# Causal mask as 64-row products beside the scores, the down product behind them, transposes together, gates by Tanh and a shorter quantisation

**Profile.** One profiled execution on the slowest core, in us unless ns is written; L12 is line 12 of the kernel. 1 busy time (PEld: TensorE's weight loads), 2 busy tenths in 40 slices (PEclk: granted clock), 3 DMA queues, 4 the chain that ended last, 5 costly groups with the idle time before them and its releaser, 6 DMA issues. The chain is left out here.

```text
span 702.6 us, 13556 instructions
## 1 busy us (share of the span) xinstructions
PE 612.2 (87%) x5225; PEld 339.5 (48%) x5225; DVE 549.0 (78%) x849; ACT 415.2 (59%) x708; POOL 381.2 (54%) x326
## 2 busy tenths in 40 slices
PE   3779899988899778999988898977988999999985
PEld 1336566655544435666665444533422444444332
DVE  6967999995664589999995258797888999966722
ACT  3767889986511248999896223442444655556762
POOL 5964999980130197999991234422117667552341
PEclk9989999999899979999999899997975999999999
DMA  5500000000010000000000000243110000000010
GB/s 170 135 3 1 2 2 2 1 2 1 1 45 1 0 0 1 3 1 3 1 2 2 0 1 0 60 121 91 40 53 3 2 1 3 3 1 2 3 48 16
DMA packets 17052, 14.59 MB, mean 21 GB/s; under 512 B 6067, under 2 KB 15069, under 8 KB 16989
## 3 DMA queue, kind: packets, MB, share of 16 engines
q1 hardware_dynamic: 16988, 13.73, 6.9%
HBM read 6.19 MB, written 1.05 MB: 10 GB/s over the span
## 5 line engine op out<-in xcount | busy, mean ns | idle before, releaser
L403 POOL TENSOR_TENSOR arena<-arena 128x512 f32<-128x512 f32 x64 | 107.7, 1704 | 43.0 <-ACT arena L646 24.4
L414 POOL TENSOR_TENSOR rn<-ss,mhalf 128x16 f32<-128x16 f32 x32 | 101.4, 3169 | 2.7
L752 ACT ACTIVATE arena<-pB 128x512 f32<-128x512 f32 x156 | 75.8, 527 | 41.0 <-PE pB L1621 40.6
L485 POOL TENSOR_SCALAR_AFFINE_SELECT arena<-arena 128x256 f32<-128x256 f32 (+1 forms) x96 | 46.6, 509 | 92.0 <-ACT arena L752 79.8
L427 POOL TENSOR_TENSOR rst<-var,mhalf 128x4 f32<-128x4 f32 x8 | 9.0, 1125 | 95.8 <-DVE var L971 95.8
L1195 DVE TENSOR_REDUCE nm<-pA 128x2 f32<-128x1024 f32 (+1 forms) x64 | 51.1, 817 | 8.3 <-PE pA L1601 8.0
L1641 PE MATMUL pE<-arena 128*9 128x256 f32 (+2 forms) x640 | 50.2, 391 | 3.6 <-DVE xs L1220 3.0
L1461 PE MATMUL pB<-identf,arena 128*128 128x128 f32 x256 | 34.8, 279 | 20.4 <-DVE arena L1008 20.4
L587 ACT ACTIVATE arena<-pC,b1e_sb 128x512 f32<-128x512 f32 (+1 forms) x24 | 16.4, 683 | 57.9 <-PE pC L1394 57.9
L1461 PEld LDWEIGHTS pB<-identf,arena 128*128 128x128 f32 x256 | 27.8, 141 | 46.1 <-DVE arena L1008 44.1
L1008 DVE TENSOR_TENSOR arena<-arena,rn 128x1024 f32<-128x1024 f32 x32 | 46.6, 1455 | 1.8 <-POOL rn L414 1.8
(11 more groups left out here) (232 smaller groups left out, 1524.4 us busy)
## 6 DMA issues: line engine op xcount, KB each, us to landing
arena<-arena SPq DMA_DIRECT2D x48, 128.0 KB, 2.6
arena<-wqkv SPq DMA_DIRECT2D x2, 768.0 KB, 4.4
x_tok<-x SPq DMA_DIRECT2D x4, 256.0 KB, 5.7
out<-lru_out SPq DMA_DIRECT2D x4, 256.0 KB, 2.4
arena<-w SPq DMA_DIRECT2D x2, 341.0 KB
rope_sb<-rope SPq DMA_DIRECT2D x1, 512.0 KB, 6.1
arena<-wo SPq DMA_DIRECT2D x2, 256.0 KB
arena<-w SPq DMA_DIRECT2D x4, 64.0 KB
```

Source lines behind the costliest of these rows:

```text
L403: pool.tensor_tensor(ropeA[:, v].rearrange("p (h d) -> p h d", h=HEADS), raw[:, g % 2, v].rearrange("p (h d) -> p h d", h=HEADS), table[:, ...
L414: pool.tensor_tensor(rn[:, g % 2, :], ss[:, g % 2, :], mhalf[:, :], ALU.pow).then_inc(s("rn_done"), 1)
L485: pool.affine_select(v, v, [[0, v.shape[1]], [1, P]], ALU.is_ge, zero, base=0, channel_multiplier=-1).then_inc(s("e_masked"), 1)
L752: act.activation(slot[:, a, lo:hi], pB[:, a, 0:hi - lo], ACT.Exp).then_inc(s("e_done"), 1)
```

**Timings so far.**

| what | value |
|---|---|
| median of 3 runs | 703.24 us (700.98 to 703.45) |
| profiled execution's own time | 704.35 us |
| its span in the trace | 702.6 us |
| mean granted TensorE clock | 0.947 |
| TensorE products busy | 612.2 us (87%) |
| TensorE weight loads busy | 339.5 us (48%) |
| VectorE busy | 549.0 us (78%) |
| ScalarE busy | 415.2 us (59%) |
| GpSimd busy | 381.2 us (54%) |

**Computes.**

```python
def _L0_attn_ref(x, Wa, Wx, ba, bx, Lam):          # a gated linear recurrence
    rt = sigmoid(einsum('bsd,hd->bsh', x, Wa) + ba)
    it = sigmoid(einsum('bsd,hd->bsh', x, Wx) + bx)
    log_a = -8.0 * softplus(-Lam) * rt
    a = exp(log_a)
    b = sqrt(1.0 - a * a) * (it * x)
    # h = a_t * h + b_t along the sequence
...
def _L0_ffn_ref(...):                              # two local transformer layers:
    # q, k, v with 8 heads of 64; l2norm and rotary on q and k; attention in windows of 64
    # (own and previous window); layer norm; gelu-gated product; residual sums
...
def _L1_attn_ref(x, wq, wk, wv, wo):               # 16 heads of 8
    scores = einsum('bhtc,bhkc->bhtk', q, k) * head_size ** -0.5
    scores = where(tril(ones((S, S))), scores, -inf)
    attn = softmax(scores, axis=-1)
    out = einsum('bhtk,bhkc->bhtc', attn, v)
    return einsum('bsv,dv->bsd', out, wo)
...
def fp4_quant_dequant(x):                          # blocks of 16 along the last axis
    scale = maximum(max(abs(xb), axis=-1, keepdims=True) / 6.0, 1e-12)
    xn = xb / scale
    idx = searchsorted(_MID, abs(xn))
    return _GRID[idx] * sign(xn) * scale
def _L1_ffn_ref(x, w_gate, w_up, w_down):
    gate, y = fp4_linear(x, w_gate), fp4_linear(x, w_up)
    h = silu(gate) * y                             # 352 channels
    return fp4_linear(h, w_down)                   # both sides quantised
...
xn = _layernorm(x)
x = x + _L0_attn_ref(xn, ...) + _L0_ffn_ref(xn, ...)
xn = _layernorm(x)
x = x + _L1_attn_ref(xn, ...) + _L1_ffn_ref(xn, ...)
```

**Change tried.**

- The causal mask of a step's scores is added by four products per phase in place of two. Each contracts 64 rows; two (one for each a) write the upper 64 query rows over all columns of the diagonal block, and two write the lower 64 query rows over its second half. They read a mask that repeats after 64 rows and an identity with 64 more columns.
- The down product stands behind the scores and masks of the third phase. It has no semaphore of its own any more: what waited for it waits for the phase.
- The three transposes of a hidden tile stand together ahead of the keys' scores of both a, in both halves of `pB`. TensorE waits for both exponentials of the second phase before them.
- The gates' Sigmoid is computed as Tanh of half the argument, with the factors carried into the decay and the inputs. The gates of batches 2 and 3 move from steps 0 and 1 to steps 1 to 4, and the probabilities of tile 0 are no longer held back behind gates.
- The quantisation's separate scaling of the reciprocal is folded into the product with it, and its scale is written for hidden values through another view of the same elements.

```diff
@@ -85,7 +85,7 @@
 
 
         identf = sb("identf", [P, P])
-        identb = sb("identb", [P, P], bf16)
+        identb = sb("identb", [P, P + 64], bf16)
         centre_sb = sb("centre_sb", [P, P])
         mean_col = sb("mean_col", [P, 1])
         rope_sb = sb("rope_sb", [P, 2, 2, TPB, DH])
...
@@ -94,7 +94,7 @@
         mask1_sb = sb("mask1_sb", [P, P], bf16)
         wa_sb = sb("wa_sb", [P, 2, D])
         lru_vec = sb("lru_vec", [P, 3])
-        lru_tmp = sb("lru_tmp", [P, 5])
+        lru_tmp = sb("lru_tmp", [P, 7])
         ln_gb = sb("ln_gb", [P, LAYERS, 2])
         b1_sb = sb("b1_sb", [P, LAYERS, 2, 3])
         b1e_sb = sb("b1e_sb", [P, LAYERS, 2, 3])
...
@@ -489,13 +489,15 @@
         @block.scalar
         def _(act):
             act.wait_ge(s("first_consts"), 64)
-            act.activation(identb[:, :], identf[:, :], ACT.Copy).then_inc(s("mask_bf"), 1)
+            act.activation(identb[:, 0:P], identf[:, :], ACT.Copy)
+            act.activation(identb[:, P:P + 64], identf[:, 0:64], ACT.Copy).then_inc(s("mask_bf"), 1)
 
             act.activation(lru_tmp[:, 0:1], lru_vec[:, 2:3], ACT.Abs).then_inc(s("lru_c"), 1)
             act.wait_ge(s("lru_c"), 1)
             act.activation(lru_tmp[:, 1:2], lru_tmp[:, 0:1], ACT.Exp, scale=-1.0).then_inc(s("lru_c"), 1)
             act.wait_ge(s("lru_c"), 2)
             act.activation(lru_tmp[:, 2:3], lru_tmp[:, 1:2], ACT.Ln, bias=1.0).then_inc(s("lru_c"), 1)
+            act.activation(lru_tmp[:, 5:7], lru_vec[:, 0:2], ACT.Copy, scale=0.5).then_inc(s("lru_c"), 1)
 
             def normalised_channels(b):
 
...
@@ -509,14 +511,16 @@
             def gate(b, n):
 
                 act.wait_ge(s("lru_ps"), 2 * b + n + 1)
-                act.activation((lru_a, lru_i)[n][b], gate_room(b, n), ACT.Sigmoid, bias=lru_vec[:, n:n + 1]).then_inc(s("lru_gates"), 1)
+                if (b, n) == (0, 0):
+                    act.wait_ge(s("lru_c"), 4)
+                act.activation((lru_a, lru_i)[n][b], gate_room(b, n), ACT.Tanh, scale=0.5, bias=lru_tmp[:, 5 + n:6 + n]).then_inc(s("lru_gates"), 1)
 
             def decays():
 
                 act.wait_ge(s("lru_c2"), 3)
                 act.wait_ge(s("lru_gates"), 2 * BATCH)
                 for b in range(BATCH):
-                    act.activation(lru_a[b], lru_a[b], ACT.Exp, scale=lru_tmp[:, 4:5]).then_inc(s("lru_exp"), 1)
+                    act.activation(lru_a[b], lru_a[b], ACT.Exp, scale=lru_tmp[:, 4:5], bias=lru_tmp[:, 4:5]).then_inc(s("lru_exp"), 1)
                 act.wait_ge(s("y_ps"), 1)
                 for b in range(BATCH):
                     act.wait_ge(s("lru_exp"), b + 1)
...
@@ -618,6 +622,8 @@
 
                         act.activation(vw0[0:WIN, c % 4, :, 0:DH], v_ps[0:WIN], ACT.Copy)
                         act.activation(vw0[WIN:P, (c + 1) % 4, :, 0:DH], v_ps[WIN:P], ACT.Copy).then_inc(s("v_copied"), 1)
+                        if 1 <= c <= 4:
+                            gate(2 + (c - 1) // 2, (c - 1) % 2)
 
                         act.wait_ge(s("qkT_ps"), c + 1)
                         if c == 0:
...
@@ -631,7 +637,7 @@
                             act.wait_ge(s("scored"), c)
 
                         act.activation(kT[:, (c + 1) % 2, :, 1, 0:WIN], k_ps[:, :, WIN:P], ACT.Copy).then_inc(s("k_kept"), 1)
-                    if 1 <= i <= NT and c != 1:
+                    if 1 <= i <= NT:
                         probabilities(c - 1)
                     if i + 2 < NT:
 
...
@@ -652,13 +658,7 @@
                         gate(1, 1)
                     if c == 0:
                         normalised_channels(2)
-                        gate(2, 0)
                         normalised_channels(3)
-                        gate(2, 1)
-                    if c == 1:
-                        gate(3, 0)
-                        gate(3, 1)
-                        probabilities(0)
                     if i >= 2:
 
                         e = c - 2
...
@@ -729,7 +729,7 @@
 
                 if a == 0:
                     if t >= 2:
-                        act.wait_ge(s("down_ps"), t - 1)
+                        act.wait_ge(s("m_ps"), 3 * (t + TILE_AT))
                     act.activation(hqT[:, t % 2, 0:2, :].rearrange("p k t -> p (k t)"), pB[:, 0, 256:512], ACT.Copy)
                 else:
                     act.activation(hqT[0:96, t % 2, 2, :], pB[0:96, 1, 256:384], ACT.Copy).then_inc(s("hqT_done"), 1)
...
@@ -829,7 +829,7 @@
             dve.wait_ge(s("lru_c2"), 1)
             dve.tensor_tensor(lru_tmp[:, 0:1], lru_tmp[:, 3:4], lru_tmp[:, 2:3], ALU.add).then_inc(s("lru_c2"), 1)
             dve.wait_ge(s("lru_c2"), 2)
-            dve.tensor_scalar(lru_tmp[:, 4:5], lru_tmp[:, 0:1], -C_LRU, None, ALU.mult).then_inc(s("lru_c2"), 1)
+            dve.tensor_scalar(lru_tmp[:, 4:5], lru_tmp[:, 0:1], -C_LRU / 2, None, ALU.mult).then_inc(s("lru_c2"), 1)
 
             dve.wait_ge(s("rope_loaded"), 16 * 7)
 
...
@@ -845,7 +845,7 @@
             def gated_inputs():
 
                 dve.wait_ge(s("lru_gates"), 2 * BATCH)
-                dve.tensor_tensor(lru_out[:, :], lru_out[:, :], xnT, ALU.mult).then_inc(s("lru_ix"), 1)
+                dve.scalar_tensor_tensor(lru_out[:, :], lru_out[:, :], 1.0, xnT, ALU.add, ALU.mult).then_inc(s("lru_ix"), 1)
 
             def squares_bounded():
 
...
@@ -861,7 +861,7 @@
                 dve.wait_ge(s("lru_ix"), 1)
                 for b in range(BATCH):
                     dve.wait_ge(s("lru_sqrt"), b + 1)
-                    dve.tensor_tensor(lru_i[b], lru_i[b], lru_u[:, b, :], ALU.mult).then_inc(s("lru_b"), 1)
+                    dve.scalar_tensor_tensor(lru_i[b], lru_i[b], 0.5, lru_u[:, b, :], ALU.mult, ALU.mult).then_inc(s("lru_b"), 1)
 
             def recurrence(b):
 
...
@@ -880,28 +880,27 @@
                     dve.tensor_reduce(qam[:, 0:nb], blocks(src), AX.X, ALU.max, apply_absolute_value=True).then_inc(s("q_amax"), 1)
                 if i == 1:
                     dve.wait_ge(s("q_amax"), n + 1)
-                    dve.tensor_scalar(sc, qam[:, 0:nb], 1.0 / 6.0, 1e-12, ALU.mult, ALU.max).then_inc(s("q_scaled"), 1)
+                    rows = 11 if kind == "hidden" else 1
+                    dve.tensor_scalar(sc.rearrange("p (a c) -> p a c", a=rows), qam[:, 0:nb].rearrange("p (c a) -> p c a", a=rows),
+                                      1.0 / 6.0, 1e-12, ALU.mult, ALU.max).then_inc(s("q_scaled"), 1)
                 if i == 2:
                     dve.wait_ge(s("q_scaled"), n + 1)
                     dve.reciprocal(qrc[:, 0:nb], sc).then_inc(s("q_recip"), 1)
                 if i == 3:
                     dve.wait_ge(s("q_recip"), n + 1)
-                    dve.tensor_scalar(qrc[:, 0:nb], qrc[:, 0:nb], 1.0 - 2.0 ** -23, None, ALU.mult).then_inc(s("q_shrunk"), 1)
+                    dve.scalar_tensor_tensor(blocks(v), qrc[:, 0:nb].unsqueeze(2).broadcast_to([P, nb, QB]), 1.0 - 2.0 ** -23,
+                                             blocks(src), ALU.mult, ALU.mult).then_inc(s("q_v"), 1)
                 if i == 4:
-                    dve.wait_ge(s("q_shrunk"), n + 1)
-                    dve.tensor_tensor(blocks(v), blocks(src), qrc[:, 0:nb].unsqueeze(2).broadcast_to([P, nb, QB]),
-                                      ALU.mult).then_inc(s("q_v"), 1)
-                if i == 5:
                     dve.wait_ge(s("q_v"), n + 1)
                     if n >= 1:
                         dve.wait_ge(s("q_sub"), n)
                     dve.tensor_scalar(c.bitcast(i32), v.bitcast(i32), EXP_MASK, None, ALU.bitwise_and).then_inc(s("q_e"), 1)
-                if i == 6:
+                if i == 5:
                     dve.wait_ge(s("q_e"), n + 1)
                     dve.tensor_scalar(c, c, 1.0, ROUND_MAGIC, ALU.max, ALU.mult).then_inc(s("q_c"), 1)
 
             def quant_a(kind, b, src):
-                for i in range(7):
+                for i in range(6):
                     quant_step(kind, b, src, i)
 
             def quant_b(kind, b):
...
@@ -1154,7 +1153,7 @@
                 if 0 <= u < UNITS:
                     if third == 0 and not late:
                         dve.wait_ge(s("up_mul"), 2 * u + 2)
-                    for j in ((0,), (1, 2, 3), ())[third] if not late else ((4,), (5,), (6,))[third]:
+                    for j in ((0,), (1, 2), ())[third] if not late else ((3,), (4,), (5,))[third]:
                         quant_step("hidden", u, q_hid[u], j)
 
             def last_tokens(k, i):
...
@@ -1172,10 +1171,10 @@
                     normalised(3)
                 if (k, i) == (1, 1):
                     dve.wait_ge(s("xqT_ps"), 2)
-                    for j in range(4):
+                    for j in range(3):
                         quant_step("tokens", 3, kept, j)
                 if (k, i) == (1, 2):
-                    for j in range(4, 7):
+                    for j in range(3, 6):
                         quant_step("tokens", 3, kept, j)
                 if (k, i) == (2, 2):
                     quant_b("tokens", 3)
...
```

(51 more changed lines are left out.)

**After the run.** Faster: a run takes 3.2% less time than it did.

The changed kernel took 680.95 us (median of 4 runs, 680.11 to 682.46), the kernel before beside it 703.35 us. The ratio is 0.968, with a 95% interval of 0.964 to 0.972: 22.4 us or 3.2% faster.

The account below looks back on a forecast made before the run. TensorE was taken to bound the kernel where layer 2's attention and feed-forward run side by side, with VectorE close behind. From 703.2 us, 11.5 in the loop and 5.7 at the start come off: 686 us, range 676 to 694.

Parts of the forecast that it names:

- products of one height share their start: Layer 1's loop on TensorE: each group of products of one height seems to pay about 0.1 us at its start.
- 0.6 to 0.7 us per step: Layer 1's loop: masks 0.3, down product 0.1 to 0.2, transposes about 0.25 us saved in each of 16 steps, about 10 us.
- forecast 1 to 2 us: Later steps of layer 1's loop, after the 16 steps: a further gain of 1 or 2 us.
- VectorE "won't stop it": Layer 1's loop: VectorE will not limit TensorE's gain, since a quantisation drops an instruction of 0.97 us every second step.
- the forecast had 11.5: Layer 1's loop: 11.5 us saved, from about 10 us in 16 steps and 1 or 2 us in later steps.
- 5.7 us at the start: Kernel's start: Tanh and Exp in one table and last gates spread over later steps give back 5 to 6 us.
- The strongest way to the other side: Tanh needs its own table, up to eight loads of 1.28 us, and transposes stall TensorE: 708 us; 0.03 for slower.

**Why the forecast of 686 us was right in direction and range, and 5 us short.**

**The main cause.** The change made the kernel 22.4 us faster (703.35 to 680.95 us) for three reasons. At the start of layer 0 the first probabilities no longer queue behind gates: with the gates still by Tanh but in their old places the kernel took 689.29 us, 8.3 us more. In layer 1's loop TensorE's products that contract the same number of rows (products of one height) now stand together: with the masks, the transposes and the down product all put back it took 690.97 us, 10.0 us more. And the shorter quantisation relieves VectorE: with it alone put back the median was 685.73 us, 4.8 us more. Times of whole kernels move by some 3 us here with the places where TensorE's clock falls, and the loop's gains depend on each other. The lengths of the stretches in the profiled executions, 22.0 us apart, are firmer: 8.4 us lie ahead of the loop, 10.2 us came with TensorE's edits once the quantisation was short, and 3.4 us with the short quantisation by itself.

**Right: products of one height share their start.** The forecast read from the chain of waits that a pair of 128-column masks costs 0.22 us and one of 256 columns 0.33, about 0.1 us more each than their columns take, and that this is paid when the height of the products changes. After the change the groups add 0.09 and 0.17 us. Fewer columns explain only a small part: a pair that runs side by side streams 192 columns for 256, and 384 for 512, which at full clock are 0.03 and 0.05 us less. The same shows at the down product, whose code is unchanged: it adds 0.86 us behind products on 64 rows and 0.72 us behind masks on 128. The Trainium skill (TensorEngine Tiling (Array Packing), Key Properties) says that changing the tiling mode drains TensorE, and that different tiles can work in parallel; by that rule masks on 64 rows behind 64-row scores pay no drain, and the trace agrees, with 0.09 us for 0.22.

**Nearly right in sum, the shares otherwise: 0.6 to 0.7 us per step.** In the loop's steps 13 to 24 the clock is full and a hidden tile is in work. There TensorE's edits took 7.1 us, 0.59 us per step (75.46 to 68.34 us with the quantisation short in both). The forecast's own terms add up to 0.65 to 0.75 us. Undone one by one there, the masks cost 1.6 us, the transposes 2.5 and the down product 2.3: 0.13, 0.21 and 0.19 us per step, where the forecast had 0.3 for the masks, 0.25 and 0.1 to 0.2. The masks were over-sized. Their saving in the third phase is given back, since the down product behind them then pays the change of height, and the other engines are close behind. In steps 25 to 30 the chain holds 0.4 us less of masks, and a step became 0.21 us shorter (29.15 to 27.92 us in six steps, forecast 1 to 2 us).

**Wrong: VectorE "won't stop it" and the quantisation is worth nothing by itself.** The forecast gave the shorter quantisation no term, because TensorE was busy for 30.00 of 30 us from 560 to 590 us. That holds from step 13 on: there, with TensorE's work as before, the short quantisation changed nothing (75.44 and 75.46 us). It does not hold in steps 8 to 12, which TensorE enters at its lower clock of 1.2 GHz. With TensorE's work as before, the short quantisation took them from 32.87 to 29.48 us. Of these 3.4 us, 1.07 lie in step 8, where the kernel before had VectorE busy for 6.43 of 6.50 us and its chain of waits ran through it, with 0.97 us for the scaling that the change folds away. The other 2.3 us lie in the four steps behind, where TensorE was full both times and its mean granted clock was 0.92 in place of 0.83. With TensorE's work shortened, the old quantisation cost 3.5 us in steps 8 to 12 at nearly the same mean clock (0.85 and 0.84), and 1.2 us from 13 to 24; from 545 to 575 us the chain of waits is then VectorE's. After the change VectorE is the fuller engine (29.83 of 30 us from 530 to 560 us), and it bounds what TensorE's edits can give: with the third transpose again between the two scores the chain of waits has 0.35 us more, and a step is 0.21 us longer. In all the loop became 13.6 us shorter, where the forecast had 11.5: TensorE's edits gave 1.3 us less than that, and the term that was put at nothing gave 3.4.

**Wrong in size: 5.7 us at the start.** The forecast counted the table load and the queue, 5 to 6 us. The two traces are 7.7 us apart when VectorE takes its third maxima of layer 0's scores (59.47 and 51.76 us), about 8 from there on through layer 0's first sixteen steps, and 8.4 at the loop. The forecast left out what idleness costs afterwards. TensorE had waited 3.15 us for the probabilities, then its granted clock was 0.50 for 6 us, and eight transposes took 1.97 us in place of 1.04. This is read from the trace and was not tried by itself. With the gates by Tanh but in their old places the wait was 1.73 us and the clock still fell to 0.51. From the second to the third maxima Tanh gave 3.0 us by itself, and the new places a further 4.9. The new places with Sigmoid were not tried. The Trainium skill (ScalarE: Activation LUTs, Table sets: the hidden batching unit) lists exp and tanh in one set; the trace agrees, since no ACT_TABLE_LOAD of 1.28 us stands among gates and probabilities any more.

**The strongest way to the other side did not come.** The forecast's 708 us rested on two things: a table of Tanh's own, and a stall of TensorE by the new wait for both exponentials ahead of the transposes. Tanh needed no table of its own beside Exp. With that wait gone and the transposes apart the kernel was 3.4 us slower, not faster, so the wait costs less than standing together gives; its own cost was not tried.

**What to carry to other kernels.**

Price small products from the chain of waits, not from their busy time, and group them by the rows that they contract: here a mask or a down product behind products of another height cost 0.1 to 0.15 us more, beyond its columns, and a transpose between two scores 0.35 us. When two engines are both over 90% full where you cut one, look in each stretch which of them ends the waits, above all where the clock is half, and shorten both; either cut alone gave less. When a stretch starts at half clock, read the granted clock beside its length before you credit an edit with the difference: 2.3 of 3.4 us were the clock's here. And when a wait of a few microseconds makes TensorE idle, add to it what its next products lose at half clock.

**What the runs showed of the hardware that was not expected.**

- The same six products of the down product add 0.86 us to the chain behind products on 64 rows and 0.72 us behind products on 128.
- The quantisation's scale, a VectorE instruction on 44 elements per partition, takes from 0.18 to 1.67 us in the changed kernel, and the one that was folded away took from 0.22 to 0.97 us in the kernel before. Writing the scale through another view of the elements did not change that: 982 ns on average in the loop before, 997 ns after.
- Where the clock is half is not fixed by the code alone. Five kernels with the same code up to step 0 of layer 1 reached it between 459.6 and 461.6 us. One that differed only in the quantisation, with an instruction more each time, reached it at 453.9 us, with a mean granted clock of 0.98 up to there and 0.96 in the changed kernel. In the loop the clock rose about 7 us sooner after the start of step 8 than before, and about 6 us sooner with TensorE's work as before and the quantisation short; why was not tried by itself.
